# Local attention: masks copied into the score bank by ScalarE two steps ahead, values projected with tokens on the partitions for two heads, their halves copied by GpSimd

## What was changed

- The two mask fills at the very start stay on TensorE. For all later steps ScalarE copies the mask from SBUF into the score bank as soon as the exponentials of that bank are done (mask_ahead), two steps ahead of the scores that accumulate on it, and TensorE waits for the semaphore "seed".
- Values are projected with tokens on the partitions, for two heads at once (jobs "v0", "v1": tokens as the stationary factor, 2 x 128 columns of Wv moving). The eight transposes per head are gone; the jobs are then spread 5 to the even and 7 or 9 to the odd heads' steps instead of 8 or 10 to each.
- A job gives the odd windows with their predecessors; the even windows' operand is put together by GpSimd, which copies halves of 64 partitions (values_of_even_blocks), in eight instructions for two heads of a sequence. Those of the first two heads stand in its queue ahead of two of the weights' low parts and of the steps.
- Keys are stored with even and odd windows apart, the mask's columns are reordered to match, and the weights arrive in the order kv0, kv1, q0, o0, q1, o1, and so on.

```diff
-    per_head = ["v", "q0", "w0", "q1", "w1", "q2", "k", "q3"]
-    jobs = [("x", k) for k in range(KD)] + [(n, h) for h in range(NKV) for n in per_head]
+
+
+
+    per_head = [["v0", "k", "v1", "q0", "q1", "q2", "q3"], ["q0", "q1", "k", "q2", "q3"]]
+    jobs = [("x", k) for k in range(KD)] + [(n, h) for h in range(NKV) for n in per_head[h % 2]]
     NJ = len(jobs)
-    los = [sum(name != "v" for name, _ in jobs[:i]) for i in range(NJ + 1)]
-    NLO = los[-1]
-    HEAD = len(per_head)
+    NLO = NJ
+    first_of = [jobs.index((per_head[h % 2][0], h)) for h in range(NKV)] + [NJ]
+    V_BUF = [0, 1, 0, 2]
     def job_slots(h, t):
-        if h + 1 < NKV:
-            cut = [0, 1, 2, 3, 4, 5, 6, 8, 8]
-            todo = [(0, KD + HEAD * (h + 1) + i) for i in range(HEAD)]
+        if h == 0:
+            cut = [0, 1, 1, 2, 3, 3, 4, 5, 5]
+            todo = [(0, i) for i in range(first_of[1], first_of[2])]
+        elif h == 1:
+            cut = [0, 0, 0, 1, 2, 3, 4, 6, 7]
+            todo = [(0, i) for i in range(first_of[2], first_of[3])]
+        elif h == 2:
+            cut = [0, 1, 1, 2, 3, 3, 4, 5, 5]
+            todo = [(0, i) for i in range(first_of[3], NJ)]
         else:
-            cut = [1, 2, 2, 3, 5, 7, 8, 10, 10]
-            todo = [(1, i) for i in range(KD + HEAD)]
+            cut = [1, 2, 2, 3, 4, 5, 6, 8, 9]
+            todo = [(1, i) for i in range(first_of[1])]
         first = [(1, 0)] if (h, t) == (NKV - 2, NT - 1) else []
         return [todo[cut[2 * t]:cut[2 * t + 1]], todo[cut[2 * t + 1]:cut[2 * t + 2]] + first]
@@ -1213,9 +1222,9 @@
         mhalf = mem.sb("mhalf", [P, NT], F32)
         xn = mem.sb("xn", [P, NT, D], F32)
         xt = [mem.sb(f"xt_{c}", [P, KD, L], F32R) for c in "hl"]
-        kT = [mem.sb(f"kT_{c}", [P, 2, WIN + L], F32R) for c in "hl"]
-        vT = mem.sb("vT", [P, WIN + L], F32)
-        V = [mem.sb(f"V_{c}", [P, 2, NT * BLK, HD], F32R) for c in "hl"]
+        HALF_K = NT + 1
+        kT = [mem.sb(f"kT_{c}", [P, 4 * HALF_K - 1, WIN], F32R) for c in "hl"]
+        V = [mem.sb(f"V_{c}", [P, 3, NT * BLK, HD], F32R) for c in "hl"]
         qT = [mem.sb(f"qT_{c}", [P, 2, NT * BLK, R, WIN], F32R) for c in "hl"]
         ident_b = mem.sb("ident_b", [P, P], BF16)
         mask = mem.sb("mask", [P, 2, BLK, PAIRS, KEYS], BF16)
...
@@ -1233,10 +1243,10 @@
         C_ps = mem.ps("C_ps", [P, BLK, R, WIN])
         Y_ps = mem.ps("Y_ps", [P, NT, D])
-        s = {n: mem.sem(n) for n in ("whi wlo const mvs rsd xn j jh jl sc mx ex rec pn tp ph pl pv ch cl y res "
+        s = {n: mem.sem(n) for n in ("whi wlo const mvs rsd xn j jh jl sc mx ex seed rec pn vd tp ph pl pv ch cl y res "
                                      "met dve pool").split()}
         w_in = [mem.sem(f"w_in{i}") for i in range(2)]
-        pieces = [(h, n) for h in range(NKV) for n in ("kv", "q", "o")]
+        pieces = [(h + a, n) for h in range(0, NKV, 2) for a, n in ((0, "kv"), (1, "kv"), (0, "q"), (0, "o"), (1, "q"), (1, "o"))]
         EARLY = 5
         slots = [i % 2 if i < EARLY else 0 for i in range(len(pieces))]
@@ -1263,6 +1273,20 @@
             with eng.Fori(1, n_batch - 1) as b:
                 body(b)
             body(n_batch - 1)
+
+        def own_keys(c, h):
+
+            n = h % 2 * (2 * HALF_K - 1)
+            return kT[c][:, n:n + 2 * HALF_K, :].rearrange("p (q t) c -> p q t c", q=2)[:, :, 0:NT, :]
+
+        def window_keys(c, h, n):
+            first, step = h % 2 * (2 * HALF_K - 1) + n // 2, HALF_K - 1 + n % 2
+            return kT[c][:, first:first + step + 1:step, :]
+
+        def own_values(c, h, half):
+
+            step = V_BUF[h + 1] - V_BUF[h]
+            return V[c][:, V_BUF[h]:V_BUF[h + 1] + 1:step, BLK * 2 * half + 1:BLK * 2 * (half + 1):BLK, :]
         def is_first(b):
             return isinstance(b, int) and b == 0
@@ -1310,13 +1334,31 @@
                 nc.gpsimd.tensor_tensor(lo, src, f32(hi), ALU.subtract).then_inc(s["wlo"], 1)
             own.link(nc.gpsimd.memset(mhalf[:, :], -0.5))
+            own.link(nc.gpsimd.memset(ones[:, :], 1.0))
             for c in range(2):
                 for i in range(2):
-                    nc.gpsimd.memset(f32(kT[c][:, i, 0:WIN]), 0.0).then_inc(s["const"], 1)
-            nc.gpsimd.memset(vT[:, 0:WIN], 0.0).then_inc(s["const"], 1)
+                    nc.gpsimd.memset(f32(kT[c][:, i * (2 * HALF_K - 1) + NT, :]), 0.0).then_inc(s["const"], 1)
+            pool.wait_ge(s["const"], 4)
+            for c in range(2):
+                own.link(nc.gpsimd.memset(f32(V[c][WIN:P, :, 0, :]), 0.0))
             nc.gpsimd.tensor_copy(ident_b[:, :], ident[:, :]).then_inc(s["const"], 1)
-            for i in range(2):
+            for i in range(3):
                 weight_lo(i)
+
+            def values_of_even_blocks(b, h, half, c):
+
+                pool.wait_ge(s["jl"] if c else s["jh"], NJ * b + jobs.index((f"v{half}", h)) + 1)
+                step = V_BUF[h + 1] - V_BUF[h]
+                bufs = slice(V_BUF[h], V_BUF[h + 1] + 1, step)
+                n = BLK * 2 * half
+                last = n + 2 * BLK if half == 0 else n + BLK
+                done = 4 * NKV * b + 4 * h + 4 * half + 2 * c
+                for i, (part, to, of) in enumerate(((slice(0, WIN), slice(n, n + 2 * BLK, BLK), slice(n + 1, n + 2 * BLK, BLK)),
+                                                    (slice(WIN, P), slice(n + BLK, last + 1, BLK), slice(n + 1, last, BLK)))):
+                    nc.gpsimd.tensor_tensor(V[c][part, bufs, to, :], f32(V[c][part, bufs, of, :]),
+                                            ones[part, 0:1].unsqueeze(2).unsqueeze(3).to_broadcast([WIN, 2, len(range(n + 1, of.stop, BLK)), HD]), ALU.mult
+                                            ).then_inc(s["vd"], 1)
+                    pool.wait_ge(s["vd"], done + i + 1)
             def band(out, above):
@@ -1330,11 +1372,25 @@
             band(mask[:, 1], 0)
             band(zeros[:, :, :, :], -WIN)
             own.link(nc.gpsimd.tensor_copy(mask[WIN:P, 1], zeros[WIN:P, :, :, :]))
+            for i in range(2):
+                there = slice((1 - i) * WIN, (2 - i) * WIN)
+                own.link(nc.gpsimd.tensor_copy(zeros[:, 0, :, i * WIN:(i + 1) * WIN], mask[:, 1, 0, :, there]))
+            own.link(nc.gpsimd.tensor_copy(mask[:, 1, 0], zeros[:, 0]))
             own.link(nc.gpsimd.memset(zeros[:, :, :, :], 0.0))
             own.link(nc.gpsimd.tensor_copy(mask[:, 0], mask[:, 1]))
-            nc.gpsimd.memset(mask[:, 0, 0, :, 0:WIN], NEG).then_inc(s["const"], 1)
-            for i in range(2, EARLY):
+            nc.gpsimd.memset(mask[:, 0, 0, :, WIN:], NEG).then_inc(s["const"], 1)
+            pool.wait_ge(s["const"], 6)
+            for half in range(2):
+                for c in range(2):
+                    values_of_even_blocks(0, 0, half, c)
+            for i in range(3, EARLY):
                 weight_lo(i)
+
+            def copies(b, h, t):
+
+                if h % 2 == 0 or t < 2 or is_last(b) and h == NKV - 1:
+                    return []
+                return [(b + (h + 1) // NKV, ((h + 1) % NKV, t - 2, c)) for c in range(2)]
             def sequence(b):
                 for h in range(NKV):
@@ -1344,6 +1400,10 @@
                         nc.gpsimd.tensor_tensor(E[:, t % 2, :, :], E[:, t % 2, :, :],
                                                 inverse[:, t % 2, :].unsqueeze(2).to_broadcast([P, BLK * PAIRS, KEYS]),
                                                 ALU.mult).then_inc(s["pn"], 1)
+                        if copies(b, h, t):
+                            pool.wait_ge(s["pn"], g + 1)
+                        for c, i in copies(b, h, t):
+                            values_of_even_blocks(c, *i)
                         if h == NKV - 2 and t == 0:
                             normal(b + 1)
                         if is_first(b) and EARLY + NT * h + t < len(pieces):
@@ -1365,12 +1425,9 @@
...
-                    dst, src = V[0][:, h % 2, n:n + NT, :], bank.rearrange("p (n d) -> p n d", d=HD)
+                    dst, src = own_keys(0, h), bank.rearrange("p (t q c) -> p q t c", q=2, c=WIN)
+                elif name[0] == "v":
+                    dst, src = own_values(0, h, int(name[1:])), bank.rearrange("p (t f d) -> p f t d", f=2, d=HD)
                 else:
                     dst, src = qT[0][:, h % 2, :, int(name[1:]), :], bank.rearrange("p (n c) -> p n c", c=WIN)
                 nc.scalar.activation(dst, src, ACT.Copy).then_inc(s["jh"], 1)
@@ -1383,6 +1440,17 @@
                                                bias=negmax[:, t % 2, i:i + 1], scale=SCALE, accum_out=sums[:, t % 2, i:i + 1])
                 ins.then_inc(s["ex"], 1)
+            def mask_ahead(t, g):
+
+                if isinstance(g, int) and g + 2 > LAST:
+                    return
+                if isinstance(g, int) and g == 0:
+                    act.wait_ge(s["const"], 6)
+                act.wait_ge(s["ex"], g + 1)
```

(78 more changed lines are left out.)

## The computation

```python
x = x + 0.5 * moe(layernorm(x));  x = x + rotary_attention(layernorm(x))
x = x + 0.5 * moe(layernorm(x));  x = x + 0.5 * ffn(layernorm(x))
x = x + local_attn(layernorm(x), Wq, Wk, Wv, Wo)      # the change is in here
x = x + 0.5 * ffn(layernorm(x))

def local_attn(x, Wq, Wk, Wv, Wo):                    # H, HK, HD, WIN = 16, 4, 128, 64
    B, T, D = x.shape
    nrep, nb, scale = H // HK, T // WIN, 1.0 / np.sqrt(HD)
    q = (x @ Wq).reshape(B, nb, WIN, HK, nrep, HD)
    k = (x @ Wk).reshape(B, nb, WIN, HK, HD)
    v = (x @ Wv).reshape(B, nb, WIN, HK, HD)
    k_prev = jnp.concatenate([jnp.zeros_like(k[:, :1]), k[:, :-1]], axis=1)
    v_prev = jnp.concatenate([jnp.zeros_like(v[:, :1]), v[:, :-1]], axis=1)
    kcat, vcat = jnp.concatenate([k_prev, k], axis=2), jnp.concatenate([v_prev, v], axis=2)
    r, c = jnp.arange(WIN)[:, None], jnp.arange(2 * WIN)[None, :]
    allowed = jnp.where(c < WIN, c > r, c - WIN <= r)
    first_block = (jnp.arange(nb) == 0)[:, None, None]
    allowed = allowed[None, :, :] & ~(first_block & (c < WIN)[None])
    scores = jnp.einsum('bnqhrd,bnkhd->bnhrqk', q, kcat) * scale
    scores = jnp.where(allowed[None, :, None, None], scores, -1e30)
    attn = jax.nn.softmax(scores, axis=-1)
    out = jnp.einsum('bnhrqk,bnkhd->bnqhrd', attn, vcat).reshape(B, T, H * HD)
    return out @ Wo
```

## Where the time went without the edit

| | |
|---|---|
| median of 3 runs | 1519.66 us |
| profiled execution, its own time | 1516.27 us |
| its span | 1514.5 us |
| granted TensorE clock over the span | 0.941 of full |
| busy TensorE, its weight loads | 1326.2 us (88%), 1025.0 us (68%) |
| busy VectorE, ScalarE, GpSimd | 923.5 (61%), 691.4 (46%), 678.9 us (45%) |
| local attention, first transposes to about the last step's | 976 to 1411 us of the span |
| in it: busy of every 40 us from 1080 to 1200: TensorE | 39.64, 40.00, 39.65 |
| VectorE, same | 21.54, 22.75, 23.71 |
| ScalarE, same | 22.04, 21.54, 23.08 |
| GpSimd, same | 6.08, 6.46, 7.26 |

### Its profile

One profiled execution on the slowest core, in us unless ns is written; L12 is line 12 of the kernel. 1 busy time (PEld: TensorE's weight loads), 2 busy tenths in 40 slices (PEclk: granted clock), 3 DMA queues, 4 the chain that ended last, 5 costly groups with the idle time before them and its releaser, 6 DMA issues. The chain is left out here.

```text
span 1514.5 us, 22991 instructions
## 1 busy us (share of the span) xinstructions
PE 1326.2 (88%) x7960; PEld 1025.0 (68%) x7996; DVE 923.5 (61%) x1817; ACT 691.4 (46%) x1580; POOL 678.9 (45%) x586
## 2 busy tenths in 40 slices
PE   5799848999999999975979659889999999999898
PEld 5699733444444443455879637668889889999777
DVE  6365667766666666544956857545655545555465
ACT  3354424544445445422435224356555545555553
POOL 5556445966756756436545264453111111111153
PEclk9999958999999999985989969899999999999999
DMA  7355030000000000025244130121000000000101
GB/s 278 113 180 184 29 87 1 1 1 1 1 1 1 1 1 1 1 103 180 81 146 146 47 122 1 35 70 36 1 2 1 2 1 1 1 1 2 67 15 42
DMA packets 51272, 75.09 MB, mean 50 GB/s; under 512 B 4032, under 2 KB 42080, under 8 KB 51168
## 3 DMA queue, kind: packets, MB, share of 16 engines
q1 hardware_dynamic: 48096, 65.30, 13.1%
q0 software_dynamic: 3072, 8.39, 1.7%
HBM read 57.17 MB, written 16.52 MB: 49 GB/s over the span
## 5 line engine op out<-in xcount | busy, mean ns | idle before, releaser
L855 POOL TENSOR_TENSOR gqa_PS<-gqa_PT 128x512 f32<-128x512 f32 x128 | 160.5, 1276 | 150.2 <-ACT gqa_PT L916 92.2
L1344 POOL TENSOR_TENSOR win_E<-win_E,win_inverse 128x512 f32<-128x512 f32 x64 | 66.6, 1040 | 296.5 <-DVE win_inverse L1467 296.5
L959 DVE TENSOR_REDUCE gqa_M<-gqa_A_ps 128x2 f32<-128x1024 f32 x126 | 153.1, 1215 | 68.8 <-PE gqa_A_ps L1107 68.4
L916 ACT ACTIVATE gqa_PT<-gqa_ring 128x512 f32<-128x512 f32 x256 | 139.1, 601 | 89.6 <-PE gqa_ring L1115 83.0
L1382 ACT ACTIVATE win_E<-win_S_ps,win_negmax 128x128 f32<-128x128 f32 x256 | 90.4, 365 | 117.4 <-DVE win_negmax L1463 117.3
L1126 PE MATMUL gqa_V_ps<-gqa_PT,gqa_V 128*64 128x512 f32 x512 | 128.5, 623 | 6.2 <-DVE gqa_sumT L969 4.8
L285 POOL TENSOR_TENSOR moe_wi_l<-moe_wi_raw,moe_wi_h 128x2048 fp32r<-128x2048 f32 x16 | 74.3, 4643 | 124.8 <-ACT moe_wi_h L319 124.7
L460 DVE CAST moe_h_h<-moe_hg 128x320 fp32r<-128x320 f32 x128 | 67.0, 524 | 79.6 <-ACT moe_hg L336 79.4
L1761 POOL TENSOR_TENSOR ffn_f_l<-ffn_f,ffn_f_h 128x512 fp32r<-128x512 f32 x48 | 62.4, 1301 | 83.1 <-ACT ffn_f_h L1784 83.1
L562 PE MATMUL moe_bank<-moe_h_h,moe_wo_h 128*128 128x320 f32 x256 | 83.4, 326 | 6.9 <-DVE moe_h_l L461 6.9
L336 ACT ACTIVATE moe_hg<-moe_bank 128x320 f32<-128x320 f32 x128 | 56.0, 437 | 72.3 <-PE moe_bank L551 71.5
(11 more groups left out here) (283 smaller groups left out, 3915.0 us busy)
## 6 DMA issues: line engine op xcount, KB each, us to landing
moe_wi_raw<-in_L_ffn_wi SPq DMA_DIRECT2D x16, 1024.0 KB, 5.4
moe_wo_raw<-in_L_ffn_wo SPq DMA_DIRECT2D x16, 1024.0 KB, 8.1
moe_xg<-slots SPq DMA_DIRECT2D x16, 256.0 KB, 7.7
expert_rows<-moe_ys SPq DMA_DIRECT2D x16, 256.0 KB, 2.2
slots<-moe_h_l SPq DMA_DIRECT2D x5, 512.0 KB, 8.8
all_X<-in_L_attn_x SPq DMA_DIRECT2D x4, 512.0 KB, 5.6
win_raw<-in_L_attn_Wo SPq DMA_DIRECT2D x8, 256.0 KB, 2.9
win_raw<-in_L_attn_Wq SPq DMA_DIRECT2D x6, 256.0 KB, 2.9
```

What stands on the lines that cost most here:

```text
L855: nc.gpsimd.tensor_tensor(PS[:, i, f, :], PT[:, f, 2 * i, :], PT[:, f, 2 * i + 1, :], ALU.add).then_inc(s["add"], 1)
L916: nc.scalar.activation(PT[:, f, k, :], ring[:, bank_of("S", g, k, f), :], ACT.Exp, scale=SCALE).then_inc(s["ex"], 1)
L959: nc.vector.tensor_reduce(M[:, j, p, :], first_scores(g, j)[:, :, 0:L], AX.X, ALU.max).then_inc(s["mx"], 1)
L1344: nc.gpsimd.tensor_tensor(E[:, t % 2, :, :], E[:, t % 2, :, :], inverse[:, t % 2, :].unsqueeze(2).to_broadcast([P, BLK * PAIRS, KEYS]), AL ...
```

## Measured

Run time went up by 1.4%.

The changed kernel takes 1539.16 us (median of 4 runs, 1538.22 to 1549.96) against 1519.41 us before on the same chip: a ratio of 1.0144, with a 95% interval of 1.0103 to 1.0185. The profiled spans are 1537.6 and 1514.5 us. Local attention, from GpSimd's first instruction in it to its first in the next phase, goes from 450.6 us (975.14 to 1425.69) to 475.7 us (973.12 to 1448.80).

What follows compares the result with a forecast made beforehand. The prediction took TensorE to bound local attention: 1519.7 us before, minus 26.5 for work removed, plus 10 for waits between engines and 8 at the start, gave about 1511 us, range 1501 to 1521.

Steps and rivals of the forecast that it cites:

- TensorE bounds local attention: In a steady window of local attention TensorE is busy 40.00 of 40.00 us, the other engines 22.8 us at most.
- The work removed: On TensorE in local attention: transposes 14 us and fills 12.5 us less, value projections about even, together -26.5 us.
- the chain that takes the place of TensorE's work: In steps with few jobs, values wait for ScalarE and VectorE: 0.3 to 0.9 us in about ten of 16, +10 us.
- The start: GpSimd's eight value copies and o0's low part precede q1's, for which TensorE waits after its first scores: +8 us.
- GpSimd's later copies: In later heads GpSimd's value copies, 4.5 us at most in a step, fit behind its multiplication.
- The strongest way to the slower side: Mask copy lengthens the maxima-to-evictions chain by 0.75 us in nearly every step: 1531 us; slower by over 0.3%: 0.13.

## Review

### Why the prediction was wrong

The prediction was 1511 us (1501 to 1521), 68% on faster; the change made the kernel slower, 1539.2 us against 1519.4.

The main cause is order, not amount: where ScalarE's copy of the mask stands among its instructions. The mask copy was put first behind the exponentials in ScalarE's step, ahead of the evictions for which TensorE waits, though its result is needed only two steps later. In the kernel before the change, the masks moved alone gave a ratio of 1.0118 with the copy in that place and 0.9932 with the same copy at the end of the step: 28 us by place alone. Two further orders cost time: the last query projection of a head right ahead of the scores that read it (put earlier, the changed kernel fell from 1.0144 to 1.0071, 11 us), and GpSimd's first value copies ahead of a weight's low part (10.7 us of wait at the start; with the low parts first the ratio was some 5 us lower, within the noise). With all three undone the whole change is at 0.9875. In the changed kernel no run moved the mask copy alone. If the effects simply add, its place is 41 - 11 - 5 = 25 us there, near the 28 us measured in the old one. Another way gives less: with the fills back on TensorE the changed kernel was 8 us faster, and the fills themselves cost TensorE 8 to 10 us, so 16 to 18 us.

Point by point:

- That TensorE bounds local attention, and that work taken from it counts, was right for the kernel before: idle for 0.00 of 40 us in the middle of it. But a busy TensorE at full clock didn't say by how little the other engines were in time. The masks' copy delays nearly every context eviction by 0.68 us, and the old kernel with this copy alone was 18 us slower.
- The work removed was said to be 26.5 us: 14 for transposes, 12.5 for fills, nothing for the new value projections. It was about 20 us: 12.7, 8 to 10 (0.13 to 0.16 us for each of 62 fills), and 1.7 us back for projections with twice the weight loads. Right in kind, too large by 6 or 7 us.
- The failed step is the chain that takes the place of TensorE's work, put at +10 us in all; by the runs it was the mask's place and the job order together, some 25 + 11 us. I followed one chain, from transposed weights to values, and its waits grew by 12 us (from 4.7 to 16.9 us), near the 10 us put down for it. I left out the second: each head's scores wait for the evictions of the last query job, and these too stand behind the mask copy, or are open altogether where that job comes last. Those waits went from 1.5 to 17.7 us, and the last step of head 1 from 6.96 to 10.42 us. The job tables stood in the diff, and my prediction used them only for the number of jobs in a step.
- The start was put at +8 us; the wait was 10.7 us. The mechanism was right and the wait a little longer than put, but with the low parts first only some 5 us came back in the time.
- The estimate had no term for the granted clock, which over local attention was 0.957 where it had been 0.977. No run shows what that cost by itself.
- That GpSimd's later copies fit behind its multiplication was right as far as GpSimd's own order goes. What they do to VectorE (last section) was missed.
- The strongest way to the slower side named the right mechanism, the mask copy ahead of the evictions, and priced it at 20 us more, 1531 us. It got too little of the chances, 13% for a slower kernel, and was itself too low by 8 us, as the job order was not in it. I never checked whether ScalarE's chain from maxima to the last eviction still fits in a step with 0.7 us added.

That ScalarE runs its instructions in the order given is what the 28 us of the mask copy's place rest on. The Trainium skill says the same on the page "PSUM — Partial Sum Buffer", section "Engine vs sequencer instructions": "ScalarE/VectorE/GpSimdE queues are strict FIFO." The traces agree: the context's eviction starts 0.78 us after the last reading of a sum with the copy ahead of it, and 0.10 us without.

### What to carry to other kernels

When work moves to an engine that is half idle, ask where in that engine's order it stands, not only how much it is: whatever isn't needed in this step goes behind everything that another engine waits for (here 28 us for one line moved, the mask copy). When work is taken from the engine that covered a latency, list every wait that it covered, and above all the producer that comes last before its consumer. A change that loses may be sound in its parts: this one, with three orders mended, was 19 us faster than the kernel before. Mend one order at a time before such a change is given up.

### What the runs showed of the hardware

VectorE's small scaling of the maxima, SBUF to SBUF, was stretched beside GpSimd's two-operand instructions. It takes 0.17 us (128x4), and 62 of 64 did so before; the others took 0.21 and 0.33 us. In the changed kernel 13 of 64 took over 0.3 us, 11 us together beyond 0.17 each, on the chain to the exponentials. Each of the 13 ended within 0.03 us of the end of an instruction on GpSimd, six of them beside low parts of weights and seven beside copies of values. One of them beside GpSimd's copies (changed kernel, timeline):

```profile
1163.88 2.15 POOL L1358 TENSOR_TENSOR win_V_l<-win_V_l,win_ones 64x512 fp32r<-64x512 f32 x2
...
1164.45 0.68 DVE L1530 TENSOR_REDUCE win_negmax<-win_S_ps 128x4 f32<-128x512 f32 x1
1165.16 0.90 DVE L1531 TENSOR_SCALAR win_negmax<-win_negmax 128x4 f32<-128x4 f32 x1
1166.09 0.37 ACT L1439 ACTIVATE win_E<-win_S_ps,win_negmax 128x128 f32<-128x128 f32 x1 [2.61 <-DVE win_negmax L1531]
```

The reduction out of PSUM keeps its 0.68 us; the scaling ends at 1166.06, as GpSimd's pair does (1166.03). Beside a weight's low part of 2.4 us it was 2.04 and 2.13 us. With the mask copy last, the last query projection earlier and the low parts first, 3 of 64 were stretched, 2.6 us together, with the same copies, so how often it happens hangs on how the two engines fall together. No run took this effect away alone, and its share of the time stays open. The Trainium skill, page "SBUF — State Buffer", section "Summary: rules for kernel authors", says that where VectorE is in its two-port mode, or reads two SBUF inputs while GpSimd reads SBUF, the second one to issue is blocked until the first finishes. The trace agrees in that the scaling ends with GpSimd's instruction; which of the two conditions it met no run here shows.

Two smaller ones. A copy over 64 partitions and 512 elements took GpSimd 1.03 us, as much as its multiplication over 128 partitions and 512 elements (1.04 us). And the mask copy starts 0.24 us after the start of ScalarE's last reading of a sum, for which it waits by a semaphore, where the context's eviction, which doesn't wait for ScalarE's own last result, starts 0.10 us after it.
